# The grouped convolution as one burst on sixteen 32x32 tiles, the v products one step later, and the residual's cross blocks cut to corners

**Profiler page.** The page is one execution under the profiler, slowest core; times in us unless marked ns, Lnnn a source line. Parts: engine busy times, 40 slices in busy tenths (PEclk is TensorE's granted clock), DMA queues, the critical chain, the costliest instruction groups (busy, mean ns, idle before and its releaser), DMA issues.

```text
span 971.8 us, 36053 instructions
## 1 busy us (share of the span) xinstructions
PE 821.7 (85%) x14618; PEld 588.6 (61%) x14618; DVE 614.4 (63%) x2279; ACT 427.7 (44%) x937; POOL 315.6 (32%) x497
## 2 busy tenths in 40 slices
PE   3159888988989879899889989989989988998975
PEld 2035555556555554787667767667657757768552
DVE  3137777777777732686656657667667567587552
ACT  0023554554554531345535535535535535545533
POOL 1325465556556510202502402403403403305114
PEclk9679999999999879899999999999999999999978
DMA  4422232222222110210010010010010010010000
GB/s 134 100 59 56 58 98 65 54 76 86 54 74 80 57 45 0 66 23 25 3 47 25 2 48 24 2 48 25 2 48 25 2 49 24 2 38 11 23 2 22
DMA packets 86076, 40.83 MB, mean 42 GB/s; under 512 B 56748, under 2 KB 77740, under 8 KB 85932
## 3 DMA queue, kind: packets, MB, share of 16 engines
q1 hardware_dynamic: 85932, 38.80, 14.8%
HBM read 15.46 MB, written 15.21 MB: 32 GB/s over the span
## 4 chain that ended last, share of the span: by engine, by line
issue 41%; POOL 9%; PE 5%; DVE 3%; POOLq 2%; ACT 0%; DVEq 0%
POOL xn L1606 4%; POOL klblk L1586 3%; PE psum L1253 2%; PE psum L1163 1%; POOL o_t L1598 1%; POOLq L1603 1%; POOL brs L1593 1%; DVE e L1436 1%; DVE mx L1435 1%; POOLq L1608 1%; PE psum L1249 0%; PE psum L1260 0%; PE psum L1233 0%; POOL seen L1597 0%; PE psum L1241 0%
## 5 line engine op out<-in xcount | busy, mean ns | idle before, releaser
L1315 ACT ACTIVATE s2c<-psum 128x256 f32<-128x256 f32 x192 | 73.6, 383 | 164.1 <-PE psum L1163 162.3
L1163 PE MATMUL psum<-st 64*64 64x80 f32 x3072 | 129.9, 239 | 16.8 <-DVE st L1400 16.4
L1163 PEld LDWEIGHTS psum<-dt,s2c 64*64 64x64 f32 x3072 | 117.0, 136 | 43.4 <-issue 42.8
L1163 PE MATMUL psum<-dt,s2c 64*64 64x80 f32 x3072 | 130.6, 236 | 14.5 <-DVE et L1410 14.3
L1163 PEld LDWEIGHTS psum<-st 64*64 64x64 f32 x3072 | 118.8, 140 | 35.1 <-issue 32.9
L1597 POOL TENSOR_TENSOR seen<-ones 128x1 f32<-128x1 f32 x16 | 3.1, 194 | 388.9 <-DVE o_t L1444 388.9
L1408 DVE SCALAR_TENSOR_TENSOR dt<-st,psum 128x256 f32<-128x256 f32 x192 | 79.2, 413 | 46.5 <-ACT s2c L1315 46.4
L1322 ACT ACTIVATE st<-psum 128x256 f32<-128x256 f32 x160 | 59.8, 384 | 57.4 <-PE psum L1163 55.7
L1202 PE MATMUL psum<-klblk,b_q 128*128 128x512 f32 x128 | 73.6, 689 | 3.4 <-DVE e L1436 3.4
L891 ACT ACTIVATE e<-psum,nm 128x256 f32<-128x256 f32 x128 | 50.1, 475 | 56.6 <-DVE nm L753 56.1
L496 PE MATMUL psum<-pad,wconv 64*64 64x256 f32 x1152 | 74.8, 403 | 0.0
(11 more groups left out here) (198 smaller groups left out, 1606.8 us busy)
## 6 DMA issues: line engine op xcount, KB each, us to landing
xs<-in_x SPq DMA_DIRECT2D x16, 256.0 KB, 3.5
q_dram<-qsb SPq DMA_DIRECT2D x16, 256.0 KB, 2.0
v_all<-v_s SPq DMA_DIRECT2D x16, 256.0 KB, 3.6
y_all<-y_s SPq DMA_DIRECT2D x16, 256.0 KB, 3.5
a_dram<-a_st SPq DMA_DIRECT2D x16, 256.0 KB, 3.4
aw<-a_dram SPq DMA_DIRECT2D x64, 64.0 KB, 2.3
b_q<-q_dram SPq DMA_DIRECT2D x16, 256.0 KB, 2.8
out<-fin SPq DMA_DIRECT2D x8, 512.0 KB, 4.0
```

Source lines behind the costliest of these rows:

```text
L1163: ins = eng.matmul(ps_p[q][r, i * SG:(i + 1) * SG], lhs[r, un, pr.start + i, 0:LM], rhs[r, un, pr.start + i, :], start=True, stop=True, sk ...
L1315: eng.activation(s2c[:, un, pr, :], src[:, :, 0:LM], ACT.Copy, scale=0.25).then_inc(s_s2, 1)
```

**Timings so far.**

| what | value |
|---|---|
| median of 3 runs | 971.05 us |
| the profiled execution's own time | 973.52 us |
| its span in the trace | 971.8 us |
| TensorE matmul busy | 821.7 us (85%) |
| VectorE busy | 614.4 us (63%) |
| ScalarE busy | 427.7 us (44%) |
| one step with a convolution (from the pad write at 198.28 us to the one at 216.39 us) | 18.11 us |
| TensorE busy, 190 to 220 us | 26.07 of 30 us, granted clock 1.00 |
| VectorE busy, 190 to 220 us | 23.51 of 30 us |
| the convolution's two pieces in one step (72 matmuls) | 2.39 and 1.96 us |
| granted clock, 345 to 380 us (last step and residual) | 0.85 |

**Reference program.**

```python
# x: (32, 16, 16, 128), f32
x = x + conv3x3(group_norm(x), kernel, groups=8) + bias       # 16 channels in and out per group
t = x.reshape(32, 256, 128)
# attention with 64 landmarks, 8 heads of 16, on layernorm(t)
nx = layernorm(layernorm(t)) * ln_g + ln_b
q, k, v = split(nx @ w_qkv)                                    # q * 16 ** -0.5
q_l, k_l = mean over each 4 tokens of q, k
attn1 = softmax(q @ k_l.T); attn2 = softmax(q_l @ k_l.T); attn3 = softmax(q_l @ k.T)
o = attn1 @ pinv(attn2, iters=6) @ (attn3 @ v)
res = conv over tokens of v, 33 taps, one kernel per head      # reaches 16 tokens each way
t = t + layernorm(t) * omega + (o + res) @ w_out + b_out
t = t + small_network(layernorm(t))
```

**Patch.** The convolution is issued as one burst after the first similarity products, on sixteen 32x32 tiles (four groups of 32 channels by four tiles of 128 tokens), into four banks; two of these, banks 3 and 4, also hold the transposes and the projections, so those now wait until ScalarE has copied the convolution out (four activations instead of two, placed ahead of the exponential of attn2). The column sums and the products of attn3 with v, with VectorE's work on them, move from the end of a step to the next one, behind the convolution and ahead of the transposes of x. In the residual the two cross blocks are cut to their nonzero 32x32 corners. The bias of the convolution is loaded with four small transfers instead of two.

```diff
-        ps_c = [bank[1], bank[2]]
+        ps_c = [bank[1], bank[2], bank[3], bank[4]]
...
-                def conv(u, par, tap):
...
-                    for half, img in ((0, 0), (1, 1), (0, 1), (1, 0)):
-                        r = slice(half * HALF_C, (half + 1) * HALF_C)
-                        ins = eng.matmul(ps_c[half][img * HALF_C:(img + 1) * HALF_C, 0:TOK], wconv[r, tap, r],
-                                         pad[r, par, img, dy:dy + SIDE, dx:dx + SIDE],
+                def conv(u, par):
+                    since(eng, s_pad, u)
+                    since(eng, s_cvt, u, 1)
+                    since(eng, s_t, u, 1)
+                    since(eng, s_kd, u, 2)
+                    rows = SIDE // 2
+                    for tap in range(KS * KS):
+                        dy, dx = divmod(tap, KS)
+                        for t in range(UT):
+                            img, top = t // 2, dy + (t % 2) * rows
+                            for j in range(P // CT):
+                                r = slice(j * CT, (j + 1) * CT)
+                                ins = eng.matmul(ps_c[j][t * CT:(t + 1) * CT, 0:P], wconv[r, tap, r],
+                                                 pad[r, par, img, top:top + rows, dx:dx + SIDE],
...
                 def attn2_sim(u):
+                    since(eng, s_cvt, min(u + 2, NU - 1) if isinstance(u, int) else u + 2)
...
# TensorE's step
                     if back:
                         sim(u, par, 0)
+                    if conv_:
+                        conv(u + 2, par)
                     if sums:
                         column_sums(u - 1, 1 - par)
+                        attn3_v(u - 1, 1 - par)
                     if front:
                         x_by_channel(u + FRONT, 1 - par)
-                    taps_of(0, 5)
                     if back:
                         attn2_sim(u)
...
                     if proj:
                         normed_by_channel(u + 1, 1 - par)
-                    taps_of(5, 9)
...
                         attn3_by_token(u, 1)
-                        attn3_v(u, par)
...
# residual
-                        for b in range(2):
-                            ins = eng.matmul(res_bank(h, a)[:, :], toep[:, h, b, a * P:(a + 1) * P],
-                                             v_by_image[:, :, b, h * D:(h + 1) * D], start=(b == 0), stop=(b == 1))
+                        eng.matmul(res_bank(h, a)[:, :], toep[:, h, a, a * P:(a + 1) * P],
+                                   v_by_image[:, :, a, h * D:(h + 1) * D], start=True, stop=False,
+                    low, high = slice(0, CT), slice(P - CT, P)
+                    for a, rows, cols in ((0, low, high), (1, high, low)):
+                        ins = eng.matmul(res_bank(h, a)[cols, :],
+                                         toep[rows, h, 1 - a, a * P + cols.start:a * P + cols.stop],
+                                         v_by_image[rows, :, 1 - a, h * D:(h + 1) * D], start=False, stop=True,
...
# VectorE's step
                     if sums:
                         keep_column_sums(u - 1)
+                        copy_w(u - 1)
                     if front:
                         channel_moments(u + FRONT)
...
                         add_t(u + 2, par)
-                    if back:
-                        copy_w(u)
...
# ScalarE's step
                         for b in range(2):
                             exps(u, 0, b)
+                    if conv_:
+                        copy_conv(u + 2, par)
+                    if back:
                         attn2_exp(u)
...
                             exps(u, 1, b)
-                    if conv_:
-                        copy_conv(u + 2, par)
```

More of the change, by code:

```diff
@@ L151, in build @@
         wconv = sb("wconv", [P, KS * KS, C], actx)
-        cb = sb("cb", [P, 2], actx)
+        cb = sb("cb", [P, P // CT], actx)
         wqkv = sb("wqkv", [P, 3 * C], actx)
@@ L208, in build @@
                  (om[:, :], omega.partition_broadcast(P)), (taps[:, :, :], conv_w),
-                 (cb[0:HALF_C, :], conv_b.rearrange("(r c) -> c r", r=2)),
-                 (cb[HALF_C:P, :], conv_b.rearrange("(r c) -> c r", r=2)),
+                 *[(cb[j * CT:(j + 1) * CT, :], conv_b.rearrange("(r c) -> c r", c=CT)) for j in range(P // CT)],
                  (bo[:, :], b_out.partition_broadcast(P))]
@@ L486, in group_var @@
                     ins.then_inc(s_gv, 1)
-                def conv(u, par, tap):
[L489 to L493, removed]
-                    for half, img in ((0, 0), (1, 1), (0, 1), (1, 0)):
-                        r = slice(half * HALF_C, (half + 1) * HALF_C)
-                        ins = eng.matmul(ps_c[half][img * HALF_C:(img + 1) * HALF_C, 0:TOK], wconv[r, tap, r],
-                                         pad[r, par, img, dy:dy + SIDE, dx:dx + SIDE],
-                                         start=(tap == 0), stop=(tap == KS * KS - 1), skip_group_check=True)
-                    if tap == KS * KS - 1:
-                        ins.then_inc(s_conv, 1)
+                def conv(u, par):
[3 more added lines that the diff above has]
+                    since(eng, s_kd, u, 2)
+                    eng.nop(nofuse=True)
+                    rows = SIDE // 2
[7 more added lines that the diff above has]
+                                                 pad[r, par, img, top:top + rows, dx:dx + SIDE],
+                                                 start=(tap == 0), stop=(tap == KS * KS - 1), skip_group_check=True)
+                    ins.then_inc(s_conv, 1)
                 def conv_by_token(u, par):
@@ L504, in conv_by_token @@
                     since(eng, s_vd, u, 1)
[L505 to L509, removed]
+                    by_block = ps_t[:, :].rearrange("p (t j c) -> p t j c", t=UT, c=CT)
+                    for j in range(P // CT):
+                        ins = eng.transpose(by_block[:, :, j, :], cvt[:, par, j * P:(j + 1) * P], ident[:, :])
                     ins.then_inc(s_tt, 1)
                 def normed_by_channel(u, par):
+                    since(eng, s_cvt, min(u + 1, NU - 1) if isinstance(u, int) else u + 1)
                     since(eng, s_nx, u)
@@ L571, in attn3_v @@
                 def attn3_v(u, par):
[L572 to L576, removed]
                     for k in range(4):
@@ L591, in column_sums @@
                     since(eng, s_a, u)
-                    since(eng, s_wd, u)
+                    since(eng, s_wd, u, 1)
+                    front = u + FRONT
+                    since(eng, s_gve, min(front, NU - 1) if isinstance(u, int) else front)
                     for n in range(PAIRS):
@@ L601, in run @@
                 def run(u, par, front, conv_, proj, back, sums):
-                    def taps_of(first, last):
-                        if conv_:
-                            for tap in range(first, last):
-                                conv(u + 2, par, tap)
                     if back:
                         sim(u, par, 0)
+                    if conv_:
+                        conv(u + 2, par)
                     if sums:
                         column_sums(u - 1, 1 - par)
+                        attn3_v(u - 1, 1 - par)
                     if front:
                         x_by_channel(u + FRONT, 1 - par)
-                    taps_of(0, 5)
                     if back:
@@ L643, in residual @@
                             eng.wait_ge(s_resd[a], h - 1)
-                        for b in range(2):
-                            ins = eng.matmul(res_bank(h, a)[:, :], toep[:, h, b, a * P:(a + 1) * P],
-                                             v_by_image[:, :, b, h * D:(h + 1) * D], start=(b == 0), stop=(b == 1))
+                        eng.matmul(res_bank(h, a)[:, :], toep[:, h, a, a * P:(a + 1) * P],
+                                   v_by_image[:, :, a, h * D:(h + 1) * D], start=True, stop=False,
+                                   skip_group_check=True)
+                    low, high = slice(0, CT), slice(P - CT, P)
[3 more added lines that the diff above has]
+                                         v_by_image[rows, :, 1 - a, h * D:(h + 1) * D], start=False, stop=True,
+                                         skip_group_check=True)
                         ins.then_inc(s_res, 1)
@@ L660, in _ @@
                     eng.wait_ge(s_vst[par], 16 * NU // 2)
+                column_sums(NU - 1, (NU - 1) % 2)
+                attn3_v(NU - 1, (NU - 1) % 2)
                 for h in range(HEADS):
                     residual(h)
-                    if h == 1:
-                        column_sums(NU - 1, (NU - 1) % 2)
                     if h == 5:
@@ L775, in copy_w @@
                     by_pair = ps_w[:, 0:W_COLS].rearrange("p (n c) -> p n c", c=VS)
-                    since(eng, s_wr, u)
                     eng.reciprocal(rr3[:, :].rearrange("p (n o) -> p n o", o=1), by_pair[:, :, 2 * D:VS]).then_inc(s_r3, 1)
@@ L787, in keep_column_sums @@
                 def keep_column_sums(u):
```

(12 more changed lines are left out.)

**Forecast.** The prediction took TensorE to bound the kernel in the steps with a convolution. From 971 us it added 20 for 14 longer steps, took off 7 for the residual and added 1 for small loads: 985 us, range 968 to 1003.

**Outcome.** Change in run time: +14.5%.

The kernel after takes 1113.93 us (median of 4 runs, 1104.83 to 1118.88) against 973.34 before: 1.145 times the time, 95% interval 1.1402 to 1.1498. 985 us had been predicted, 1003 as the upper end. All runs told here ran in the chip's faster state but one: of the four with the new order alone the longest, 1005.52 us, was in the slower one; it is in that kernel's median of 997.84 us and not in its ratio.

What follows compares the result with a forecast made beforehand.

Steps and rivals of the forecast that it cites:

- the cost of the burst: Convolution in each step: 288 matmuls at the v products' pace, an estimated 2.9 us against 4.35 before.
- the wait of 1.55 us stays: TensorE's wait for ScalarE's copies, now ahead of the first similarities, which overwrite the banks those copies read: still 1.55 us.
- the group moments start later: VectorE's copies of column sums and v products now come ahead of the group moments: 1.1 us.
- the q projection waits for the normed copy: In each step the q projection starts at about 11.7 us after the first similarities instead of 9.55, 2.1 us later.
- A step was to grow by 1.4 us: Net growth: q projection 2.1 us later, 1.25 of v products gone behind it, about 0.5 added; 14 steps, 20 us.
- its parts, 5.7, 1.1 and 4.7 us: Time to q projection: similarities, burst, sums and v products 5.7; VectorE's copies 1.1; moments to normed copy's end 4.7.
- The residual was to save 7 us: Residual stage: half of 64 matmuls become corners; if a head's two overlap, 16 durations of 437 ns go, 7 us.
- Slower was the likelier side: Whole kernel: chance 0.58 for slower by over 1%, 0.29 for within 1%, 0.13 for faster by over 1%.
- The strongest other side: Burst takes half of 4.35 us, VectorE's chain packs a microsecond tighter: kernel at 960 us; faster by over 1%, chance 0.13.

Runs made afterwards that it cites:

- a loop of 1,136 instructions: Kernel after, sixteen-tile burst only every other step, 64x64 tiles in the others, column sums, group means and v products full width: 1072.22 us, 1.1025 times before.
- a loop of 1,696: Kernel after, burst kept, but v products on 128x64 tiles, column sums and group means on the full width: 1106.69 us, 1.1396 times before.
- 2,128 instructions: Kernel before, with its column sums multiplied eight times over: 1129.0 us, 1.164 times before.

**Why the prediction was wrong.**

The measured outcome, 1.145 times the time, has one main cause: TensorE's instructions are not there in time. The change makes TensorE's loop too long to be kept, and its instructions are then brought again on every pass, 256 at a time. The convolution goes from 72 to 288 matmuls a step, the loop's two steps from 1,232 to 2,096 matmul and weight-load instructions. With the new order kept and the convolution put back on four 64x64 tiles the kernel took 997.84 us; the 116 us above that are what the 288 matmuls cost in this kernel. 88 of them fall into the ten steps of the loop (30.04 us a step for 21.20), the rest outside it, mainly in straight-line steps, whose bursts stop in the same way, as they did in a kernel with a loop of 1,136 instructions too (2.27 us in one stop). That it is the loop's length and not the tiles was shown from both sides. The kernel before, with nothing but its column sums repeated, ran without refetching at 1,488 instructions (994.88 us) and with it at 1,744 (1075.59 us, 27.0 us a step for 19.6). And the same burst of 288, in a loop of 1,136 instructions, took 3.99 us without a stop, where it took 7.8 us in the kernel after. In a loop of 1,696 it did both: 3.99 us while no instruction packet came, in the second pass, and 7.0 us in pieces, with packets, in the third.

In the trace three things make up the loss of a step, here of the one that begins at 205.8 us. The stops in burst and v products are 1.43 + 1.82 + 1.35 = 4.6 us. At the loop's jump, every second step, TensorE stands 3.4 to 4.5 us, where 1.3 to 1.6 of waiting for ScalarE's copies would have been anyway. And the clock fell: the granted clock had been 1.00 in these steps and was 0.74 on the mean of 130 to 330 us, that is at 1.2 GHz for part of the time, seen from the rows after TensorE had stood, though not after every stop. Eight matmuls of the similarities then took 2.07 us for 1.13, the four of attn2 1.98 for 1.08. The Trainium skill's page "TensorE: Matmul & The Clock Gate" (Part 1: The HAM clock gate) says that idling brings the engine to half rate; the trace agrees, with those two pairs of numbers. Not all of the fall belongs to the supply: with the new order alone, without such stops, the clock was 0.92 in the same stretch. Of the 8.8 us that a step is longer than with the order alone, the stops make 4.5 us (37.6 us in the 8.3 steps from 130 to 380 us) and the jump 1.2 us beyond the wait that would have been there; the 3.1 us left are an estimate of what the clock took, net of waits that grew shorter.

The Trainium skill's page "Runtime: NRT & Kernel Launch" (Instruction fetch mechanics) states that instructions are refilled in 16 KiB blocks of 256, and that a taken branch outside what is held costs a fetch before it goes on. The trace agrees: packets of 16 KB, stops 128 matmuls with their loads apart, up to 4.5 us at the jump. The same section puts TensorE's store at 2,048 instructions; here a loop of 1,696 matmuls and weight loads was no longer kept after its second pass and one of 1,488 was, and the measurement decides.

Point by point:

- The step that failed: the cost of the burst, "at the pace of the v products, 128 in 1.29 us, that is an estimated 2.9 us". That pace had been seen for 256 instructions in a loop that was kept. Multiplied to 576 instructions it left out where they come from: their supply, the jump and the clock stood in the sum at nothing. In the kernel after the burst took 7.8 us, and even without any stop 3.99, which is 13.9 ns a matmul and not 10.1. So the tiles win nothing over the 64x64 ones, which took 4.12 us in one burst.
- The new order was foreseen rightly: the wait of 1.55 us stays, the group moments start later, the q projection waits for the normed copy. A step was to grow by 1.4 us with a burst of 2.9 us. With the burst at the 4.12 us of four tiles that sum gives 2.6, and the kernel with the order alone measured 2.65 (21.20 against 18.55). That they agree so closely is in part luck: a step of that kernel that ran wholly at the full clock, from 213.16 to 233.26 us, took 20.1 us, 1.9 more than before, and most of the rest is the clock. The sum had a slip too: its parts, 5.7, 1.1 and 4.7 us, make 11.5 and not 11.7.
- The residual was to save 7 us; the stage saved 4.1. The corners do overlap, but a head took 2.90 us and not 2.6, and the first head ran at the lower clock (3.78 us for its full products against 1.98). In the kernel after even that was eaten up: the last step before it was 5.5 us longer, with two stops in its v products.
- Slower was the likelier side in the prediction, and slower it was, but for another reason in the main: of the 11.5 us that a step grew, the order that was to make it slower has 2.65. The strongest other side named was a faster kernel. The far side, a much slower one, was not seen: none of the terms had the number of instructions in it, which had risen by 70% in the loop.

What stays open: where between 1,488 and 1,696 the limit lies, what else counts toward it, why the loop of 1,696 was kept for its second pass and not after, and what sets the 3.4 to 4.0 us from one stop's end to the next, which the traces show but do not explain.

**What to carry to other kernels.**

Before cutting a product into smaller tiles, count the instructions of one pass of TensorE's loop, weight loads included (an f32 product is two matmuls and two loads), and compare it with a loop that is known to be kept; here 1,488 was and 1,696 was not, past its second pass. In code that isn't kept, straight-line code and a loop's first pass too, TensorE got 256 instructions in about 3.7 us, 14 ns each on the mean, so a dense run of small matmuls stops while a few wide ones don't. "issue" ahead of TensorE at regular distances of 128 matmuls, a long one at the loop's jump, and packets on the instruction queue that don't cease once the loop runs are the signs to look for.

**What the runs showed of the hardware that had not been expected.**

- A kept loop brings its instructions in its first pass, 5 to 7 packets of 16 KB, and then none at all; one that isn't kept brought 7 to 10 on each pass.
- At the jump of a loop that isn't kept TensorE stood 3.4 to 7.05 us (the longest with 2,128 instructions), at that of a kept one, in the old order, 0.43 to 0.53.
- 32x32 tiles with 128 columns ran at 13.9 ns a matmul on sixteen tiles (288 in 3.99 us), 64x64 tiles with 256 columns at 57 ns on four (72 in 4.12 us): the same time for the same convolution. At 10.1 ns a matmul (128 in 1.29 us) the 128x32 tiles with 33 columns were the fastest issue seen.
- With weights of 128 columns a product with 33 moving columns took 117 ns (32 in 3.74 us), so the v products on narrow tiles are worth 2.5 us a step over the full width.
